# Two of graph 0's Chebyshev levels in feature-major (message) form, and the initial loads over two queues

**Trace summary.** The page is one execution under the profiler, slowest core; times in us unless marked ns, Lnnn a source line. Parts: engine busy times, 40 slices in busy tenths (PEclk is TensorE's granted clock), DMA queues, the critical chain, the costliest instruction groups (busy, mean ns, idle before and its releaser), DMA issues.

```text
span 149.6 us, 3179 instructions; the slowest of 8 cores (147.8 to 149.6 us)
## 1 busy us (share of the span) xinstructions
PE 138.0 (92%) x1094; PEld 131.4 (88%) x1094; DVE 113.5 (76%) x421; ACT 96.0 (64%) x251; POOL 13.3 (9%) x40
## 2 busy tenths in 40 slices
PE   7997999999999999999999997999999999998820
PEld 7876999999999999999899874999999999994810
DVE  0339999999997799999998998914803398459961
ACT  3166877487887399782999955995133588119671
POOL 2000000000000000003000033000303100310150
PEclk9999999999999999999999999999999999999996
DMA  4999100000000000000000000000000000000012
GB/s 120 246 260 346 46 7 2 0 4 0 0 0 4 0 0 0 7 0 0 0 4 0 0 2 2 4 0 0 4 0 0 0 4 0 0 0 2 4 36 104
DMA packets 2319, 4.53 MB, mean 30 GB/s; under 512 B 256, under 2 KB 1152, under 8 KB 2176
## 3 DMA queue, kind: packets, MB, share of 16 engines
q1 hardware_dynamic: 2160, 4.13, 9.1%
q10 hardware_dynamic: 144, 0.20, 0.5%
HBM read 3.81 MB, written 0.52 MB: 29 GB/s over the span
## 4 chain that ended last, share of the span: by engine, by line
PE 74%; DVE 10%; DMA 7%; issue 3%; POOL 2%; SPq 2%; POOLq 1%; ACT 1%; DVEq 0%
PE bank L293 14%; PE bank L504 13%; PE bank L289 8%; PE bank L290 8%; DMA x_all<-x_nat 7%; PE bank L343 6%; PE bank L345 6%; PE bank L493 5%; PE bank L469 3%; PE bank L429 3%; PE bank L553 2%; DVE stats L1046 2%; PE bank L463 2%; POOL rstd L1332 1%; DVE moments L1057 1%
## 5 line engine op out<-in xcount | busy, mean ns | idle before, releaser
L504 PE MATMUL bank<-lifted,adjT 128*128 128x130 f32 x192 | 23.0, 275 | 0.0
L1332 POOL TENSOR_TENSOR rstd<-moments,minus_half 128x2 f32<-128x2 f32 x16 | 11.3, 707 | 128.0 <-DVE moments L1057 128.0
L504 PEld LDWEIGHTS bank<-lifted,adjT 128*128 128x128 f32 x192 | 22.2, 191 | 0.0
L343 PE MATMUL bank<-adjT_hi,hN_hi 128*128 128x256 f32 x72 | 19.0, 290 | 0.0
L345 PE MATMUL bank<-adjT_lo,hN_hi 128*128 128x256 f32 x72 | 18.5, 283 | 0.0
L289 PE MATMUL bank<-mT_hi,w_hi 128*128 128x256 f32 x60 | 17.9, 300 | 0.0
L290 PE MATMUL bank<-mT_hi,w_lo 128*128 128x256 f32 x60 | 16.9, 283 | 0.0
L293 PE MATMUL bank<-mT_lo,w_hi 128*128 128x256 f32 x60 | 16.5, 284 | 0.0
L345 PEld LDWEIGHTS bank<-adjT_lo,hN_hi 128*128 128x128 f32 x72 | 13.8, 191 | 0.0
L343 PEld LDWEIGHTS bank<-adjT_hi,hN_hi 128*128 128x128 f32 x72 | 13.7, 191 | 0.0
L293 PE MATMUL bank<-adjT_hi,hN_lo 128*128 128x256 f32 x72 | 13.0, 284 | 0.0
(11 more groups left out here) (171 smaller groups left out, 357.9 us busy)
## 6 DMA issues: line engine op xcount, KB each, us to landing
adjT<-adj_tr SPq DMA_DIRECT2D x4, 256.0 KB, 7.8
mask<-adj_nat SPq DMA_DIRECT2D x1, 1024.0 KB, 10.6
x_all<-x_nat SPq DMA_DIRECT2D x2, 256.0 KB, 7.4
out<-x_all SPq DMA_DIRECT2D x4, 128.0 KB, 2.1
temp<-temp_pack SPq DMA_DIRECT2D x1, 448.0 KB, 8.9
temp<-temp_pack SPq DMA_DIRECT2D x1, 384.0 KB, 8.7
keep<-keep_pack ACTq DMA_DIRECT2D x1, 194.5 KB, 5.1
late<-late_pack SPq DMA_DIRECT2D x1, 66.0 KB, 9.4
```

What stands on the lines that cost most here:

```text
L343: mm(messages_in(g, a), hN_hi[g][:, j, :], adjT_hi[:, a, j, :], start=(j == 0), stop=False, skip_group_check=True)
L504: last = mm(cheb_rows(g, power, b)[:, t, :], adjT[:, b, j, tile(t)], lifted[g][:, nth, j, :], start=False, stop=(j == NT - 1), skip_group_ ...
L1332: tt(rstd[i][g][:, tiles], moments[i][g][:, tiles, 1], minus_half[:, tiles], ALU.pow).then_inc(rstd_ready[g], 1)
```

**Timings so far.**

| what | before |
|---|---|
| median of runs | 151.06 us |
| profiled execution, its own time | 151.41 us |
| span of the slowest core in the profile (all cores 147.8 to 149.6) | 149.6 us |
| TensorE busy | 138.0 us (92%) |
| VectorE, ScalarE, GpSimd busy | 113.5, 96.0, 13.3 us |
| granted TensorE clock, 0 to 130 us | 1.00 |
| ScalarE copies into `lifted` (128x260) | 12 of 389 ns |
| VectorE remainders into `mT_lo` (128x256) | 20 of 417 ns |

**Reference program.**

```python
# per graph: x is 512 x 128, adj is 512 x 512, shared by all graphs
x = layernorm(x + gated_gnn(x, adj))      # 5 steps: m = adj @ h; gates from m and h; h updated
x = layernorm(x + attention(x, adj))      # masked softmax over rows, ELU
x = layernorm(x + chebyshev(x, adj))      # both adjacency inputs of it are adj:
                                          # x W0 + adj x W1 + adj^2 x W2 + adj^3 x W3   (W1..W3: pairs summed)
x = layernorm(x + edge_attention(x, adj)) # scores normalised over the whole graph, softmax, sigmoid
```

**Patch.** The first two lifted levels of graph 0 (powers 2 and 1) are formed with features on partitions: `wide_part` puts W x into a 256-column bank as one fp32 product, `wide_lift` adds three fp32r products per node tile from a split copy of the rows above, `wide_cols` copies the result, and `wide_turn` transposes it back to rows; for power 1 two score columns are added by products of 2 columns. Power 0, and all of graph 1, keep `weigh` and `lift`. The loads are shared between the queues of SyncE and ScalarE, x of graph 0 in two halves, the gate weights in two parts, u5T moved from `keep` to `late`. The stage lists of TensorE, ScalarE and VectorE are put in another order, warm-up products go from 12 to 7, and six products stand ahead of the last gather. Only the core of the diff is shown; semaphores are renamed and re-counted accordingly.

```diff
+        wide_hi, wide_lo = (hN_hi[0], nodes(mT_hi[0])), (hN_lo[0], nodes(mT_lo[0]))
+        wide_cols_of = hT[0]
+
+        def wide_rows(level, a):
+
+            if level:
+                return mix[0][a][:, H:N].rearrange("p (t d) -> p t d", t=HT)
+            return cheb_rows(0, NT - 1, a)[:, :, 0:D]
+
...
-            sp.dma_start(x_all[:, 0], x_nat[0]).then_inc(x_loaded[0], 16)
-            sp.dma_start(adjT[:, 0, 0:HT, :], adj_tr[0]).then_inc(adjT_loaded[0], 16)
-            sp.dma_start(adjT[:, 0, HT:NT, :], adj_tr[1]).then_inc(adjT_loaded[1], 16)
-            sp.dma_start(adjT[:, 1, 0:HT, :], adj_tr[2]).then_inc(adjT_loaded[2], 16)
-            sp.dma_start(adjT[:, 1, HT:NT, :], adj_tr[3]).then_inc(adjT_loaded[3], 16)
-            gates_end, end = TEMP["w3T"][1], TEMP["cheb"][1]
-            sp.dma_start(temp[:, 0:gates_end], temp_pack[:, 0:gates_end]).then_inc(gates_loaded, 16)
-            sp.dma_start(x_all[:, 1], x_nat[1]).then_inc(x_loaded[1], 16)
-            sp.dma_start(late[:, :], late_pack).then_inc(late_loaded, 16)
+            def quarter(a, part):
+                sp.dma_start(adjT[:, a, part * HT:(part + 1) * HT, :], adj_tr[2 * a + part]).then_inc(
+                    adjT_loaded[2 * a + part], 16)
+
+            def weights(first, last, loaded):
+                a, b = TEMP[first][0], TEMP[last][1]
+                sp.dma_start(temp[:, a:b], temp_pack[:, a:b]).then_inc(loaded, 16)
+
+            sp.dma_start(x_all[:, 0, 0:HT], x_nat[0, 0]).then_inc(x_first_loaded, 16)
+            quarter(0, 0)
+            quarter(1, 0)
+            weights("w4T", "w4T", w4_loaded)
+            weights("w5T", "w3T", gates_loaded)
             sp.dma_start(w_ext[:, 0:D], w_gat).then_inc(gat_loaded, 16)
-            sp.dma_start(temp[:, gates_end:end], temp_pack[:, gates_end:end]).then_inc(temp_loaded, 16)
             sp.dma_start(mask[:, :, :], adj_nat).then_inc(adjN_loaded, 16)
...
                 for _ in range(products):
                     mm(gate[1][1][:, 0:P], mean_of[:, :], mean_of[:, :], start=True, stop=True)
 
-            def keep_warm(g, nth, products):
-
-                pe.wait_ge(edge_scores_ready[1], 1)
+            def keep_warm(products):
+
+                pe.wait_ge(normal_ready[2][1], 2)
                 for _ in range(products):
-                    mm(prow_bank(1)[:, 0:P], mean_of[:, :], mean_of[:, :], start=True, stop=True)
+                    mm(gather_bank(1, 0)[:, 0:P], mean_of[:, :], mean_of[:, :], start=True, stop=True)
...
             def lift(g, power, a, b):
 
                 nth = NT - 2 - power
-                pe.wait_ge(lift_copied[g], at(nth, a))
+                pe.wait_ge(lift_copied[g], at(nth, a) if g else a + 1)
                 for t in range(HT):
                     for j in range(a * HT, (a + 1) * HT):
                         last = mm(cheb_rows(g, power, b)[:, t, :], adjT[:, b, j, tile(t)], lifted[g][:, nth, j, :],
                                   start=False, stop=(j == NT - 1), skip_group_check=True)
                 if a:
                     last.then_inc(lift_ready[g], 1)
+
+            def wide_part(power, a):
+
+                if a == 0 and power == 2:
+                    pe.wait_ge(cheb_ready, 1)
+                pe.wait_ge(x_copied[0], 4 + 2)
+                if power == 1:
+                    pe.wait_ge(nodes_hi_ready[0], GNN_PARTS + a + 1)
+                    pe.wait_ge(nodes_lo_ready[0], GNN_PARTS + a + 1)
+                mm(wide_bank(power, a)[:, 0:H], w_cheb[:, power, 0:D], x2T[0][:, half(a)], start=True, stop=False,
+                   skip_group_check=True)
+
+            def wide_lift(power, a, part):
+
+                level = 2 - power
+                pe.wait_ge(nodes_hi_ready[0], GNN_PARTS + at(level, part))
+                for j in range(part * HT, (part + 1) * HT):
+                    mm(wide_bank(power, a)[:, 0:H], wide_hi[level][:, j, :], adjT_hi[:, a, j, :], start=False, stop=False,
+                       skip_group_check=True)
+                    mm(wide_bank(power, a)[:, 0:H], wide_hi[level][:, j, :], adjT_lo[:, a, j, :], start=False, stop=False,
+                       skip_group_check=True)
+                pe.wait_ge(nodes_lo_ready[0], GNN_PARTS + at(level, part))
+                for j in range(part * HT, (part + 1) * HT):
+                    last = low_mm(wide_bank(power, a)[:, 0:H], wide_lo[level][:, j, :], adjT_hi[:, a, j, :], j == NT - 1)
+                if part:
+                    last.then_inc(m_ready[0], 1)
+
+            def wide_turn(level, a):
+
+                pe.wait_ge(x_copied[0], 4 + 2 + at(level, a))
+                for t in range(HT):
+                    source = wide_cols_of[:, tile(a * HT + t)]
+                    if level:
+                        mm(cheb_rows(0, 1, a)[:, t, 0:D], source, ident, start=(t == 0), stop=True, is_transpose=True,
+                           skip_group_check=True)
+                        last = mm(cheb_rows(0, 1, a)[:, t, D:D + 2], source, late[:, LATE["a_i"][0]:LATE["a_j"][1]],
+                                  start=False, stop=True, skip_group_check=True)
+                    else:
+                        last = nc.tensor.transpose(mix[0][a][:, H + t * P:H + (t + 1) * P], source, ident)
+                last.then_inc(h_turned[0], 1)
...
-                    (warm_up, 12), (start_turn, 0, 0), (start_turn, 0, 1), (state_part, 0, 0, 0),
-                    (state_part, 0, 0, 1), (message_high, 0, 0, 0, 0), (message_high, 0, 0, 0, 1),
-                    (message_high, 0, 0, 1, 0), (message_high, 0, 0, 1, 1), (start_turn, 1, 0), (r_high, 0, 0, 0),
-                    (r_low, 0, 0, 0), (r_high, 0, 0, 1), (r_low, 0, 0, 1), (fold,), (candidate_part, 0, 0, 0),
...
+                    (warm_up, 7), (start_turn, 0, 0), (start_turn, 0, 1), (state_part, 0, 0, 0),
+                    (message_high, 0, 0, 0, 0), (message_high, 0, 0, 0, 1), (message_high, 0, 0, 1, 0),
+                    (message_high, 0, 0, 1, 1), (state_part, 0, 0, 1), (r_high, 0, 0, 0), (start_turn, 1, 0),
+                    (r_low, 0, 0, 0), (r_high, 0, 0, 1), (r_low, 0, 0, 1), (message_high, 1, 0, 0, 0), (fold,),
...
-                    (x2_turn, 0, 0), (x2_turn, 0, 1), (weigh, 0, 3, 0), (weigh, 0, 2, 1), (weigh, 0, 3, 1),
-                    (weigh, 0, 2, 0), (lift, 0, 2, 0, 0), (lift, 0, 2, 1, 0), (lift, 0, 2, 0, 1), (lift, 0, 2, 1, 1),
-                    (prob_turn, 1, 0), (prob_turn, 1, 1), (prob_turn, 1, 2), (prob_turn, 1, 3), (attend, 1, 0),
-                    (attend, 1, 1), (attend, 1, 2), (attend, 1, 3), (weigh, 0, 1, 1), (weigh, 0, 1, 0),
-                    (lift, 0, 1, 0, 1), (lift, 0, 1, 0, 0), (lift, 0, 1, 1, 0), (lift, 0, 1, 1, 1), (x2_turn, 1, 0),
-                    (x2_turn, 1, 1), (weigh, 0, 0, 0), (lift, 0, 0, 0, 0), (lift, 0, 0, 1, 0), (weigh, 0, 0, 1),
-                    (lift, 0, 0, 0, 1), (lift, 0, 0, 1, 1), (weigh, 1, 3, 0), (weigh, 1, 3, 1), (weigh, 1, 2, 0),
...
+                    (x2_turn, 0, 0), (x2_turn, 0, 1), (weigh, 0, 3, 0), (wide_part, 2, 1), (weigh, 0, 3, 1),
+                    (wide_part, 2, 0), (wide_lift, 2, 0, 0), (wide_lift, 2, 0, 1), (wide_part, 1, 0),
+                    (wide_lift, 2, 1, 0), (wide_part, 1, 1), (wide_lift, 2, 1, 1), (prob_turn, 1, 0),
+                    (prob_turn, 1, 1), (wide_turn, 0, 0), (wide_turn, 0, 1), (prob_turn, 1, 2), (prob_turn, 1, 3),
+                    (attend, 1, 0), (attend, 1, 1), (attend, 1, 2), (attend, 1, 3), (weigh, 0, 0, 1),
+                    (wide_lift, 1, 1, 0), (weigh, 0, 0, 0), (wide_lift, 1, 0, 0), (wide_lift, 1, 0, 1),
+                    (wide_lift, 1, 1, 1), (x2_turn, 1, 0), (wide_turn, 1, 0), (wide_turn, 1, 1), (x2_turn, 1, 1),
+                    (lift, 0, 0, 0, 0), (lift, 0, 0, 1, 0), (lift, 0, 0, 0, 1), (lift, 0, 0, 1, 1), (weigh, 1, 3, 0),
...
+                    (edge_offset, 2), (edge_offset, 3), (keep_warm, 6), (gather, 1, 0), (gather, 1, 1),
+                    (gather, 1, 2), (gather, 1, 3)):
...
             def issue_loads():
                 act.dma_start(keep[:, :], keep_pack).then_inc(keep_loaded, 16)
+                act.dma_start(x_all[:, 0, HT:NT], x_nat[0, 1]).then_inc(x_loaded[0], 16)
+                for a in range(2):
+                    act.dma_start(adjT[:, a, HT:NT, :], adj_tr[2 * a + 1]).then_inc(adjT_loaded[2 * a + 1], 16)
+                act.dma_start(x_all[:, 1].rearrange("p (a t) d -> p a t d", a=2),
+                              x_nat[1].rearrange("a p t d -> p a t d")).then_inc(x_loaded[1], 16)
+                act.dma_start(late[:, :], late_pack).then_inc(late_loaded, 16)
+                a, b = TEMP["cheb"]
+                act.dma_start(temp[:, a:b], temp_pack[:, a:b]).then_inc(temp_loaded, 16)
...
             def lift_rows(g, power, a):
 
                 nth = NT - 1 - power
-                if nth == 0:
+                if not g:
+                    act.wait_ge(h_turned[0], GNN_TURNS + 2 + a + 1)
+                elif nth == 0:
```

(142 more changed lines are left out.)

340 lines of the change are left out of this document (119 added, 221 removed).

**Estimate beforehand.** TensorE was taken to bound the Chebyshev stretch, busy for all 18.00 us from 95 to 113, with the gain expected from the start. The sum was 151.06 - 0.1 - 1.3 + 0.6 = 150.3 us, range 148.8 to 151.7.

**Effect.** New time over old: 1.0315, so slower.

The change made the kernel slower: 155.9 us median (154.99 to 156.5, 4 runs) against 151.06 us (4 runs of before), a ratio of 1.0315 with a 95% interval of 1.0257 to 1.0374. The profiled execution took 156.5 us, the slowest of the four, with spans of 151.6 to 154.6 us; that of before took 151.41 us, with 147.8 to 149.6 us.

The account below looks back on a forecast made before the run.

Parts of the forecast that it names:

- The work of the Chebyshev levels: TensorE, two levels of graph 0: 8.96 us of lifts and weighing removed, about 8.9 us added; 0.1 us gained.
- The added latency between levels: Between Chebyshev levels: copy, remainder, copy back and turn, mostly covered by graph 1's attention; 0.6 us of waiting allowed.
- The new stage order and the six products before the last gather: Stage order elsewhere, and six products fitting into idle time before the last gather: counted as nothing.
- The start: Initial loads: parallel queues land adjacency quarters and first weights earlier, so TensorE's unbroken work starts 1.3 us earlier.
- The way to slower that was named: Graph 1's x no earlier than 13.4 us, extra copies holding TensorE 0.6 us between levels: 151.7 us; slower given 0.25.

**Why the prediction was wrong.**

The main cause of the slowdown is the division of the loads over two queues. It lets the 1 MB mask, first read at 46.3 us, move beside `late` (the packed small weights) and x of graph 1, which TensorE waits for in strict order near 13 to 17 us. Holding the mask back until `late` had landed, with nothing else changed, brought the ratio to before from 1.0315 down to 1.0081; putting all loads back in one queue brought it to 1.0037. In the profiles `late` landed at 12.0 to 13.6 us on the eight cores before, at 16.6 to 17.3 after, and at 12.5 to 13.0 with the mask held back.

- **The work of the Chebyshev levels.** It was said that 8.96 us of lifts and weighing are replaced by about 8.9 us of fp32r products, turns and score products. This held: the stretch, TensorE busy throughout, takes 20.71 us after and 20.65 before.
- **The added latency between levels.** 0.6 us of waiting was allowed for the copy, remainder, copy back and turn. There is none on TensorE: those 20.71 us hold the added copies, graph 1's attention and x turns covering them.
- **The new stage order and the six products before the last gather.** Counted as nothing, and so it was: 25.02 us in both kernels from graph 1's first weighing to the last gather.
- **The start.** This is the step that failed. It said that two queues bring the data ahead of x of graph 1 earlier, and that TensorE's unbroken work, which begins with the turn (transposition) of that x, starts 1.3 us sooner. In the profiles, on the mean of the eight cores, graph 0's messages, its first products with the adjacency, did begin 0.45 us sooner (at 7.57 us instead of 8.02). But the turn of graph 1's x began 2.2 us later (14.25 instead of 12.09), and the fold, a short stage that multiplies small weights out of `late`, 3.8 us later (17.19 instead of 13.41). The 1.3 us had no sum behind them, and the wait of 0.94 us for x of graph 1 that they were to shrink was that of one core: on three of the eight TensorE did not wait for this load at all. The DMA was already nearly full (0.95 of its time from 8 to 12 us before, 0.99 after), so one load could come earlier only at the cost of another, and the sum looked only at the 2.1 MB ahead of x of graph 1. It did not ask which loads the second queue would put beside them. Before, the mask was last in a single queue and could not pass anything. After, on the slowest core, it was issued at 3.80 us and landed at 16.6, and `late` landed at 16.7 instead of 13.6; TensorE stood 2.14 us for it at the fold. Even with the mask held back x of graph 1 landed at 12.3 to 12.7 us, where before it had landed at 11.5 to 12.0 on seven cores.
- **The clock, which the sum had no term for.** With the waits of 0.71 us for x of graph 1 and 2.14 us for `late`, the slowest core's granted clock fell to 0.50, 1.2 in place of 2.4 GHz, and 256-column products took 0.21 us instead of 0.12 for 5.77 us. The same products took 3.1 us in a run that kept the full clock, so this core lost about 2.7 us more. In the profiled execution the clock fell on seven of eight cores, which had waited 2.2 to 3.5 us in all for these two loads. The eighth had waited 1.5 us and kept the full clock; there the first stage ahead of the Chebyshev levels began at 94.34 us, against 95.73 to 97.07 on the others and 90.64 to 92.36 before.
- **The way to slower that was named,** x of graph 1 landing no earlier than 13.4 us, was near the mark for the load (it landed at 13.2 to 15.6 us on the eight cores) but put its price at the extra copies between the levels, and not at the wait and the clock behind it.

Moving the place of the wait does not cure it: with the fold put four stages later in TensorE's order, no core waited for `late`, and the kernel still took 1.0301 times the time of before; x of graph 1 was late instead, and the move added a wait of 0.80 us for a copy of the fold's result. With products on constants in the waits the clock stayed full from 12 to 26 us in the profile, and the median ratio was still 1.0281 and 1.0302. So the lateness of the loads is shown to be the cause; how the loss divides between wait and clock is shown for the traced execution only.

What remains, 0.8% with the mask held and 0.4% with all loads in one queue, stays open. In those profiles the slowest core waits 1.7 us for the second half of graph 0's x, or 2.3 us for the first adjacency quarter. Half or more of its message products then take 0.5 to 0.63 us instead of 0.38. The change also cut the warm-up products from 12 to 7; whether that or the waits made these products slow is not shown, as no run put the warm-up back.

The Trainium skill, page "DMA: Bandwidth & Descriptors", section "Queues, rings and completion order", says that each DMA engine goes round the queue rows that have work, a packet at a time. This case's runs agree: on the slowest core `late` took 13.4 us with the mask in the other queue, and 9.8 us with the mask held back. The Trainium skill, page "TensorE: Matmul & The Clock Gate", section "What's actually happening", says that the clock follows how busy the array has been of late; the trace agrees, 0.50 from 16 to 20 us, behind 2.03 us of work in the 4 us before.

**What to carry to other kernels.**

Here the DMA was already nearly full (0.95 of its time), and a second queue did not make the loads that mattered faster; it gave up the order that one queue had kept, and a load that was large and needed late competed with what was needed next. Read the wait that a change is to shrink on every core, not on the slowest alone. Before dividing loads, list for each queue what can run beside the operand that the critical engine waits for, and hold the large late load back with a wait on that operand. A wait of about two microseconds on a busy TensorE may cost more than itself: on the slowest core here 2.14 us of waiting were followed by 5.77 us at half clock.

**What the runs showed that was not expected.**

- Within one execution the clock fell on seven cores, which had waited 2.2 to 3.5 us in all for x of graph 1 and `late`, and not on the eighth, which had waited 0.7 us for x of graph 1 and 0.8 us for `late`.
- The profile's clock column can read 1.00 where products run slow: with the mask held, most of graph 0's message products on the slowest core took 634 ns, the time of such a product where the column reads 0.50 in another run, against 379 ns before.
- Keeping the clock at 1.00 from 12 to 26 us, with products on constants in the wait, moved the start of the stage just ahead of graph 0's Chebyshev levels from a mean of 96.32 to 94.58 us in the profiled executions (the first the slowest of its four, the second the fastest), and the median time by nothing that can be measured.
- The longer chain of each message-form level (copy, remainder, products, copy back, turn) cost TensorE 0.06 us in all.
